# When the scaling products of GpSimd start: before or after the second half's routing weights

## The diff under test

POOL waits for `comb_s` to reach 2, so for the routing weights of both halves, before its first `scale_act`. On PE, `gate_up(9)` and the transposes of the second half's `combine` stand ahead of `down(2)`, the first routed down product; `gate_up(10)` stands ahead of `down(5)`. Nothing else differs, and no operation is added or removed.

```diff
@@ the program of POOL
             rest_weights(4)
             rest_weights(5)
+            pool.wait_ge(comb_s, NCH)
             scale_act(0)
             scale_act(1)
             scale_act(2)
@@ the program of PE
             down(4)
             gate_up(7)
             gate_up(8)
+            gate_up(9)
+            transpose_combine(1)
             down(2)
-            gate_up(9)
+            gate_up(10)
             down(5)
-            transpose_combine(1)
-            gate_up(10)
             down(6)
             gate_up(11)
             down(7)
```

## The computation

```python
topk_idx, tw = _route(x, router_w, bias)      # sigmoid scores, 2 of 4 groups, top 4 of 16
combine = (jax.nn.one_hot(topk_idx, E, dtype=tw.dtype) * tw[..., None]).sum(1)
h = jnp.einsum('td,edf->etf', x, gate_w)
u = jnp.einsum('td,edf->etf', x, up_w)
y = jnp.einsum('etf,efd->etd', jax.nn.silu(h) * u, down_w)
routed = jnp.einsum('etd,te->td', y, combine)
sh = jax.nn.silu(x @ sh_gate_w) * (x @ sh_up_w) @ sh_down_w
return (routed + sh).reshape(hidden_states.shape)
```

## Where the time went without the edit

| | |
|---|---|
| measured time, median of 3 | 197.72 us |
| profiled execution, its time and its span | 197.51 us, 195.8 us |
| busy share of PE, DVE, ACT, POOL | 91%, 73%, 55%, 64% |
| granted TensorE clock, mean | 0.998 |
| POOL, `scale_act` (L585) of the first four routed units | 122.71 to 124.09, 124.03 to 126.53 (two), 127.42 to 128.71 us |
| DVE, the scan of the late routing (L1121) | starts at 124.34, takes 1.13 us |
| DVE, `combine` of the second half (L1137) | 129.76 to 129.99 us |
| PE busy in 150 to 190 us | 40.0 of 40 us |
| POOL busy in 150 to 180 us | 29.36 of 30 us |

### Profiler output for the unedited kernel

The page is one execution under the profiler, slowest core; times in us unless marked ns, Lnnn a source line. Parts: engine busy times, 40 slices in busy tenths (PEclk is TensorE's granted clock), DMA queues, the critical chain, the costliest instruction groups (busy, mean ns, idle before and its releaser), DMA issues.

```text
span 195.8 us, 4580 instructions
## 1 busy us (share of the span) xinstructions
PE 177.4 (91%) x1685; PEld 132.6 (68%) x1685; DVE 143.2 (73%) x305; ACT 107.5 (55%) x211; POOL 124.7 (64%) x181
## 2 busy tenths in 40 slices
PE   5899989999899889899988899799979999999992
PEld 5688766666666367676767675456648788888882
DVE  5784595878767969989888699972447677577565
ACT  6458686767655555444593383234235655664550
POOL 4384699655775553666673311733999999998800
PEclk9999999999999999999999999999999999999999
DMA  5987200001123000000000003505995455310003
GB/s 152 311 230 223 54 3 5 2 3 36 27 56 92 3 0 0 0 3 0 2 0 3 0 2 115 160 2 156 319 342 165 156 155 167 114 50 0 0 2 107
DMA packets 17718, 15.75 MB, mean 80 GB/s; under 512 B 2224, under 2 KB 13568, under 8 KB 17568
## 3 DMA queue, kind: packets, MB, share of 16 engines
q1 hardware_dynamic: 16832, 15.13, 25.3%
q10 hardware_dynamic: 864, 0.33, 0.6%
HBM read 14.86 MB, written 0.59 MB: 79 GB/s over the span
## 4 chain that ended last, share of the span: by engine, by line
PE 53%; DVE 17%; ACT 9%; POOL 9%; issue 6%; DMA 4%; SPq 2%; DVEq 0%; POOLq 0%
PE banks L1478 5%; PE banks L1306 3%; DMA vbd<-comb_rows 3%; POOL kbd L480 3%; PE banks L1520 3%; PE banks L1499 3%; PE banks L1504 3%; PE banks L1502 3%; PE banks L1500 3%; PE banks L1501 3%; PE banks L1521 3%; PE banks L1503 3%; PE banks L1522 3%; DVE sum L1023 2%; DVE mx L1013 2%
## 5 line engine op out<-in xcount | busy, mean ns | idle before, releaser
L766 ACT ACTIVATE s<-banks 128x512 f32<-128x512 f32 x36 | 21.3, 598 | 31.0 <-PE banks L1501 30.6
L585 POOL TENSOR_TENSOR act<-act,vbd 128x512 f32<-128x512 f32 x15 | 23.6, 1577 | 7.0 <-DMA vbd<-comb_rows 5.9
L585 POOL TENSOR_TENSOR qk_fold<-qk_fold,vbd 128x512 f32<-128x512 f32 x15 | 22.9, 1538 | 1.7 <-DVE qk_fold L1147 1.3
L480 POOL TENSOR_TENSOR kbd<-kbd,rs 128x1024 f32<-128x1024 f32 x7 | 13.3, 1902 | 12.6 <-DVE rs L1027 12.6
L1147 DVE TENSOR_TENSOR act<-s,banks 128x512 f32<-128x512 f32 x20 | 13.6, 686 | 10.4 <-ACT s L766 7.6
L1499 PE MATMUL banks<-x3hi,gu_lo 128*128 128x512 f32 x36 | 16.6, 461 | 2.1 <-DVE qk_fold L1147 2.0
L1147 DVE TENSOR_TENSOR qk_fold<-s,banks 128x512 f32<-128x512 f32 x16 | 10.9, 686 | 9.1 <-PE banks L1504 5.8
L638 POOL TENSOR_TENSOR gu_lo<-gu_w,gu_hi 128x256 fp32r<-128x256 f32 x14 | 10.8, 768 | 10.0 <-ACT gu_hi L772 10.0
L1478 PE MATMUL banks<-vo_fold,p2T 128*128 128x128 f32 x128 | 16.0, 278 | 0.5 <-ACT p2T L760 0.5
L760 ACT COPY p2T<-banks 128x512 f32<-128x512 f32 x16 | 8.6, 588 | 14.3 <-PE banks L1466 14.2
L1478 PEld LDWEIGHTS banks<-vo_fold,p2T 128*128 128x128 f32 x128 | 14.9, 191 | 1.3 <-ACT p2T L760 1.3
(11 more groups left out here) (176 smaller groups left out, 470.1 us busy)
## 6 DMA issues: line engine op xcount, KB each, us to landing
vbd<-comb_rows SPq DMA_DIRECT2D x30, 256.0 KB, 3.9
wkv_sb<-in_L_xattn_w_kv_dram SPq DMA_DIRECT2D x1, 1024.0 KB, 7.6
gu_w<-in_L_ffn_gate_w_dram SPq DMA_DIRECT2D x16, 64.0 KB, 2.2
gu_w<-in_L_ffn_up_w_dram SPq DMA_DIRECT2D x16, 64.0 KB, 3.5
vo_fold<-in_L_ffn_down_w_dram SPq DMA_DIRECT2D x1, 960.0 KB, 6.2
wq_sb<-in_L_xattn_w_q_dram SPq DMA_DIRECT2D x1, 512.0 KB, 5.1
wout_sb<-in_L_xattn_w_out_dram SPq DMA_DIRECT2D x1, 512.0 KB, 6.7
x<-in_x_dram SPq DMA_DIRECT2D x3, 128.0 KB, 2.8
```

The costliest lines, as they stand in the source:

```text
L480: engine.tensor_tensor(p2[:, t % 4, :, :], p2[:, t % 4, :, :], rs2[:, t % 2, :].unsqueeze(2).to_broadcast([P, H2, CTX]), ALU.mult).then_in ...
L585: pool.tensor_tensor(act_of(k), act_of(k), spread[:, j % SPREAD, :], ALU.mult).then_inc(scale_s, 1)
L766: sc.activation(sil[:, k % 2, :], bank[2 * (k % 2)], ACT.Silu).then_inc(sil_s, 1)
```

## Timing with the edit

The kernel now needs 1.4% less time.

The changed kernel took 195.65 us (median of 5 runs, 194.44 to 196.77), the kernel before 197.82 us beside it (5 runs, 197.53 to 199.41). The ratio is 0.986, with a 95% interval of 0.982 to 0.991: faster by 1.4%. The profiled execution took 195.96 us, with a span of 194.2 us after 195.8 us.

The account below looks back on a forecast made before the run. Bound by the chain through DVE's routing, transposes, HBM trip, POOL's scaling and split up to the first split down product, then by full PE until 190 us; 1.70 + 0.1 + 1.09 - 0.65 = 2.2 us won gives 195.5 us (194.7 to 196.6).

Parts of the forecast that it names:

- The main cause: DVE's second-half routing: four small operations slowed by POOL's scaling products save about 3.9 us, `combine` ready near 126.1 instead of 130.0.
- the sum: On PE: 1.70 + 0.1 + 1.09 - 0.65 = 2.2 us won, with nothing behind giving it back.
- Unit 9 without a gap: On PE: unit 7's multiply ends near 124.4, unit 9's gate product follows unit 8's at 124.8 without gap, 1.7 us won.
- the price: On PE: POOL's first scaling runs from 126.1 to 127.4, so the first routed down product waits about 0.65 us.
- The step that missed: At the first split down product: POOL 3.3 us earlier, product ready near 142.3 before PE wants it, 1.09 us gap closes.
- the old wait of the transposes: On PE, at the transposes of `combine`: a wait before the change, counted as 0.1 us won.
- TensorE's only gaps: PE behind 124.8 us: 1.70 us before unit 9's gate product, 1.09 before first split down product; at most about 2.8 won.
- The strongest way to the other side: DVE slow for a reason other than POOL: `combine` stays at 130.0, PE waits, 199.0 us; chance of slower 0.04.

## Review

### Why the prediction was right, and which step of it missed

A unit here is one expert on one half of the tokens: TensorE makes its gate and up products (`gate_up`), DVE multiplies them, POOL scales the result by the routing weights, and TensorE adds the down product. From unit 12 on the scaled unit is first split in two parts, the low one by a subtraction on DVE; "split down product" means such a unit's.

**The main cause held.** The prediction blamed POOL for four small DVE operations of 1.1 to 1.3 us in the second half's routing. Without POOL beside them they take 0.22 to 0.28 us, and the routing weights are done at 126.46 instead of 129.99 us: 3.5 us earlier, where 3.9 were forecast; counted from unit 7's gate product, which ran 0.38 us later in the second trace, it is 3.9 us (8.09 us before, 4.18 now). With four meaningless products of POOL put in at the old times the four long operations came back, the weights were done at 130.49 us, and the kernel took 199.8 us instead of 195.65 (198.5 to 200.9). That the second half's weights come 3.5 us earlier, because POOL is silent while DVE computes them, is what the change lives on.

The Trainium skill, page "SBUF — State Buffer", section "Who interferes with whom", says that a DVE instruction with two SBUF inputs contends with a GpSimd instruction that reads SBUF, since its second input comes through the interface that the two share, while one with at most one SBUF input does not, outside the modes that use both ports. The traces agree: the four long ones read two SBUF tensors, while DVE's reduction of one (0.22 us) and its products that read a PSUM bank (0.69 us) keep their times beside POOL.

**Both halves of the change are needed, as the sum assumed.** With POOL's wait alone the kernel took 198.65 us against 197.73 before: the weights were ready at 126.1 us, but TensorE came to their transposes at 130.7, behind two down products. With the new order alone it took 198.17 us: DVE stayed slow, and TensorE stood still for 2.55 us ahead of unit 9 and 0.92 us ahead of the transposes, most of which it took back by finding the first split down product ready. Neither is clearly apart from the kernel before. Together they took 195.65 us.

**Unit 9 without a gap, and the price.** TensorE's 1.70 us of idle time ahead of unit 9's gate product went, as forecast, since the multiply of unit 7 ended at 124.88 instead of 127.35 us. The first routed down product now waits for POOL's first scaling: 0.65 us were forecast, 0.71 measured.

**The step that missed.** The prediction let the first split down product be ready near 142.3 us, before TensorE wants it, so that its 1.09 us gap closes. The gap is still 0.90 us. POOL's scaling of that unit was indeed early (done at 140.50 us, 3.3 us earlier than before), but DVE's subtraction behind it took 3.04 us instead of 1.09: it started at 141.19, inside an unbroken run of three POOL products and a weight split, 139.22 to 143.69, and ended only 0.54 us after that run. It is the very mechanism that the prediction had found in the routing, and it wasn't applied to this operation, which also reads two SBUF tensors. The term was 1.09 us and came in at 0.19. With POOL told to wait once until that subtraction was done, it took 0.69 us, the gap was gone and the kernel took 194.85 us, in another set of runs than the 195.65 us (194.44 to 196.77). In that trace the stretch up to the first split unit is 1.18 us shorter, and 0.42 us are lost again behind it, where two later subtractions meet POOL (1.25 and 1.20 us) and TensorE waits for them.

**The sum, and the luck in it.** Forecast were 1.70 (unit 9) + 0.1 (the old wait of the transposes) + 1.09 (the first split down product) - 0.65 (the first routed down product) = 2.2 us. From unit 7's gate product to the first split product (121.90 to 145.60 us before, 122.28 to 144.28 now) are 23.70 and 22.00 us: 1.70 us won. The term of 0.1 us was too small. In the kernel before, unit 5's down product, the transposes and unit 10's gate product started 1.07 and 0.69 us apart; with POOL's wait alone, in the same order and with every input ready, 0.86 and 0.36 us. So TensorE had waited 0.54 us there, 0.21 for `combine` and 0.33 for DVE's multiply of unit 8, which stood behind it and ended at 130.58 us. With that, 1.70 + 0.54 + 0.19 - 0.71 = 1.7 us. From the first split product to the last product of the experts another 0.23 us were won (43.35 us before, 43.12 now). About 0.2 of them are a wait for the fourth split unit at 152.10 us, which the changed kernel hasn't. The prediction took TensorE's only gaps to be the two of 1.70 and 1.09 us, but these small waits show as no idle time, only as starts that are further apart than 0.23 us. That they made up for most of the term that missed is luck: 1.9 us in the traces, 2.17 us between the medians, 2.2 us forecast, and so 195.65 us measured where 195.5 were forecast.

**The strongest way to the other side** was that DVE is slow for a reason other than POOL, with 199.0 us. The run with the extra POOL products, where that holds by force, took 199.8 us with an added wait structure of its own; the changed kernel itself shows that the condition was false.

### What to carry to other kernels

Look in the timeline for small DVE operations that take four to six times as long as the same line elsewhere in the trace, and for what GpSimd does beside them; if they lie on the chain that sets the end, let GpSimd wait, even at the price of starting its own long run 3.8 us later. Then move what consumes the earlier result forward in the in-order engine's program, and fill the place with work that is already possible: here neither step was worth anything without the other. Having found such a lock once, test every operation of the same kind on the new critical chain for it, since moving GpSimd's work moves the collisions too. And count TensorE's waits by the distances between starts, beside its idle time: here 0.75 us of waits stood in stretches that the records show as busy.

### What the runs showed of the hardware

The length of the delay isn't bounded by one GpSimd instruction: one trace shows this, that of the changed kernel. In the kernel before, each long DVE operation ended soon after the POOL product beside it (0.08 us behind those that ended at 124.09 and 128.71 us), and the subtraction took 1.09 us although it met a run of three back-to-back products; those three took 4.23 us, the third of them 1.75 where the first took 1.30. In the changed kernel the same three products took 3.78 us, as if nobody had come between them, and the subtraction stood through the ends of two of them and of a weight split, 3.04 us in all. The Trainium skill, page "SBUF — State Buffer", section "SBUF: two separate sides", describes the shared pair as "an **exclusive lock**, not a bandwidth split", held for the whole instruction by whoever started first. The traces agree with exclusion, but show that the one who waits doesn't always get its turn when that instruction ends. What decides whether it does, no run here shows.
